# Attention and ternary FFN in one launch: three score quads as float32r products, ten blocks of values one unit later, waits and side steps reordered

## The diff under test

- The quads of key tiles 5, 6 and 7 of the first group are computed from float32r operands: VectorE splits K0 (those tiles) and Q0_with_shift into a rounded part and a remainder (four operations), and TensorE accumulates three products for each head instead of one float32 product.
- Ten blocks of values (HELD_BACK) are multiplied one unit later. The pieces of the first group's values are spread differently over tiles and units.
- The attention outputs are transposed behind units 18 and 22 instead of 12 and 23, the weights behind 15 and 11 instead of 16 and 20 (w_proj first now), the first half of the hidden layer behind 26 instead of 27.
- On VectorE the second part of the first keys is made behind the flag, and the weights are centred and copied ahead of the first output's division.
- Pairs of waits are in another order, and TensorE waits for the keys' second part behind the load of the flag; the wait for the shifted queries stands at the quad.

```diff
@@ -121,7 +121,8 @@
 
 
 
-DONE_BY = {u: [b for b in range(len(BLOCKS)) if (HG * b + HG - 1) // UNIT_BANKS == u] for u in range(len(UNITS))}
+HELD_BACK = (2, 4, 5, 8, 11, 13, 14, 16, 19, 21)
+DONE_BY = {u: [b for b in range(len(BLOCKS)) if (HG * b + HG - 1) // UNIT_BANKS + (b in HELD_BACK) == u] for u in range(len(UNITS))}
 
 
 EXPS = [(first_banks(jt)[run[0]], len(run), first_slots(jt)[run[0]], slice(0, HALF), jt + 1) for jt in range(TILES) for run in first_runs(jt)]
@@ -140,18 +141,19 @@
 UNSHIFTED = FIRST_EXPS[AHEAD]
 
 
-OUT_AT = [12, 23]
+OUT_AT = [18, 22]
 LOW_RANK_AT = 4
+FIRST_SPLIT = 5
 
 
 
 PIECES = [(0, None)] + [(jt, half) for jt in range(1, TILES) for half in range(QN)]
-BEHIND_TILE = [0, 1, 2, 1, 2, 2, 0]
-BEHIND_FIRST_UNIT, BEHIND_RING = 4, 2
-BEHIND_UNIT = {0: 1}
-W_AT = [16, 20]
+BEHIND_TILE = [0, 1, 1, 2, 2, 2, 2]
+BEHIND_FIRST_UNIT, BEHIND_RING = 2, 1
+BEHIND_UNIT = {0: 2}
+W_AT = [15, 11]
 FFN_T_AT = 25
-FFN_H_AT = [27, 29]
+FFN_H_AT = [26, 29]
 WARM_UP = [12, 6]
 
 
@@ -192,6 +194,8 @@
 
         K0, Q0 = sb("K0", [P, T]), sb("Q0", [P, OWN])
         Q0S = sb("Q0_with_shift", [P, OWN])
+        K0P = [sb(f"K0_part{i}", [P, P * (TILES - FIRST_SPLIT)], F32R) for i in range(2)]
+        Q0P = [sb(f"Q0_part{i}", [P, OWN], F32R) for i in range(2)]
         QM0 = sb("QM0", [P, OT, P])
         QM = sb("QM", [P, OT, HG, D, PLACES_OF_CHANNEL])
         KT = sb("KT", [P, GROUPS - 1, T], F32R)
@@ -276,6 +280,7 @@
         s_wc, s_own = sem("s_w_column"), sem("s_first_heads_marked")
         s_xt, s_xc = sem("s_rows_transposed"), [sem(f"s_rows_transposed_copied{i}") for i in range(2)]
         s_k0, s_q0 = sem("s_first_keys"), sem("s_first_queries")
+        s_parts = sem("s_first_keys_and_queries_split")
         s_ks, s_qs = sem("s_k_places"), sem("s_q_places")
         s_moved = [sem(f"s_operands_moved{g}") for g in range(1, GROUPS)]
         s_vz = sem("s_values_cleared")
@@ -481,8 +486,8 @@
             act.wait_ge(s_lw, 32)
             nc.scalar.activation(fbv[:, :], fbv_ps, ACT.Copy, scale=gate_c[:, 0:1]).then_inc(s_factors, 1)
 
+            act.wait_ge(s_clear, 1)
             act.wait_ge(s_bias, 1)
-            act.wait_ge(s_clear, 1)
             for n, (first, banks, at, columns, scored) in enumerate(EXPS):
 
                 act.wait_ge(s_S, scored)
@@ -543,8 +548,8 @@
                 last = nc.tensor.transpose(u_ps[:, P * c:P * (c + 1)], u_sb[:, c, :], ident[:, :])
             last.then_inc(s_lt, 1)
 
+            pe.wait_ge(s_sq, 2)
             pe.wait_ge(s_hw, 1)
-            pe.wait_ge(s_sq, 2)
             for t in range(TILES):
                 last = nc.tensor.matmul(sums_ps[:, H * t:H * (t + 1)], squares[:, P * t:P * (t + 1)], head_w[:, :],
                                         start=True, stop=True)
@@ -562,12 +567,21 @@
             pe.wait_ge(s_lw, 32)
             pe.wait_ge(s_xc[1], 1)
             nc.tensor.matmul(fbv_ps, fbT[:, :], v_sb[:, :], start=True, stop=True).then_inc(s_lt, 1)
+            pe.wait_ge(s_bound, 1)
             pe.wait_ge(s_ident_bf, 1)
-            pe.wait_ge(s_bound, 1)
             nc.tensor.matmul(bounds_ps, bounds[:, :].to_broadcast([P, P]), ident_bf[:, :], start=True, stop=True).then_inc(s_bb, 1)
+            pe.wait_ge(s_k0, 1)
             pe.wait_ge(s_q0, 1)
-            pe.wait_ge(s_k0, 1)
             score_quad(0, Q0).then_inc(s_S, 1)
+
+            def score_quad_split(jt):
+
+                for k, q in ((0, 0), (0, 1), (1, 0)):
+                    for h in range(HG):
+                        rows, at = slice(QUAD_ROWS * h, QUAD_ROWS * (h + 1)), P * (jt - FIRST_SPLIT)
+                        last = nc.tensor.matmul(bank(first_banks(jt)[h]), K0P[k][rows, at:at + P], Q0P[q][rows, :],
+                                                start=(k, q) == (0, 0), stop=(k, q) == (1, 0), tile_position=(QUAD_ROWS * h, 0))
+                return last
 
             def maxima():
 
@@ -666,7 +680,7 @@
                     pe.wait_ge(s_w1, 1)
                 else:
                     pe.wait_ge(s_tern, 2)
-                take_aux((s_wd, i + 1))
+                take_aux((s_wd, 2 - i))
                 for c in range(HC):
                     last = nc.tensor.transpose(aux_ps[:, P * c:P * (c + 1)],
                                                wfc[:, c, :] if i == 0 else wpj[:, P * c:P * (c + 1)], ident[:, :])
@@ -708,12 +722,12 @@
                     take_aux((s_relu, 1 + i))
                     hidden_half(i, aux_ps)
 
-            pe.wait_ge(s_k0, 2)
+            pe.wait_ge(s_flag, 1)
             pe.wait_ge(s_xc[0], 1)
             pe.wait_ge(s_xc[1], 1)
             pe.wait_ge(s_factors, 2)
-            pe.wait_ge(s_flag, 1)
             general = pe.value_load(flag[0:1, 0:1])
+            pe.wait_ge(s_k0, 2)
             score_quad(1, Q0).then_inc(s_S, 1)
             with pe.If(general == 1):
                 maxima()
@@ -724,13 +738,16 @@
 
             pe.wait_ge(s_E, FIRST_EXPS[0] + 1)
             warm_up(WARM_UP[1], o_bank)
-            pe.wait_ge(s_q0, 2)
             for jt in range(AHEAD - 1, TILES - 1):
 
                 pe.wait_ge(s_E, FIRST_EXPS[jt] + 1)
+                if jt + 1 == AHEAD:
+                    pe.wait_ge(s_q0, 2)
                 if jt + 1 == OT:
                     pe.wait_ge(s_k0, 3)
-                score_quad(jt + 1, Q0S).then_inc(s_S, 1)
+                if jt + 1 == FIRST_SPLIT:
+                    pe.wait_ge(s_parts, 4)
+                (score_quad(jt + 1, Q0S) if jt + 1 < FIRST_SPLIT else score_quad_split(jt + 1)).then_inc(s_S, 1)
                 first_values(BEHIND_TILE[jt])
 
 
@@ -902,11 +919,11 @@
             dve.wait_ge(s_sums, 1)
             nc.vector.tensor_reduce(bounds[:, :], sums_ps, AX_X, ALU.max).then_inc(s_bound, 1)
             first_keys(0, slice(0, P))
-            first_keys(0, slice(P, OWN))
             dve.wait_ge(s_bb, 1)
             nc.vector.tensor_reduce(bmax[:, :], bounds_ps, AX_X, ALU.max).then_inc(s_bmax, 1)
             dve.wait_ge(s_bmax, 1)
             nc.vector.tensor_scalar(flag[:, :], bmax[0:1, :], SHIFT_LIMIT, None, ALU.is_gt).then_inc(s_flag, 1)
+            first_keys(0, slice(P, OWN))
             ch.link(nc.vector.tensor_scalar(bneg[:, :], bmax[:, :], -1.03, -1e-3, ALU.mult, ALU.add))
 
             nc.vector.scalar_tensor_tensor(out=shift_all[:, :], in0=bmax[:, :], scalar=SHIFT_LIMIT, in1=bneg[:, :],
@@ -979,6 +996,17 @@
             with dve.If(general == 1):
                 maxima()
 
+            def split_first_group():
+                keys = K0[:, P * FIRST_SPLIT:T]
+                dve.wait_ge(s_k0, 3)
+                nc.vector.tensor_copy(K0P[0][:, :], keys).then_inc(s_parts, 1)
+                dve.wait_ge(s_q0, 2)
+                nc.vector.tensor_copy(Q0P[0][:, :], Q0S[:, :]).then_inc(s_parts, 1)
+                dve.wait_ge(s_parts, 1)
+                nc.vector.tensor_tensor(out=K0P[1][:, :], in0=keys, in1=K0P[0][:, :].bitcast(F32), op=ALU.subtract).then_inc(s_parts, 1)
+                dve.wait_ge(s_parts, 2)
+                nc.vector.tensor_tensor(out=Q0P[1][:, :], in0=Q0S[:, :], in1=Q0P[0][:, :].bitcast(F32), op=ALU.subtract).then_inc(s_parts, 1)
+
             def row_magnitudes():
 
                 dve.wait_ge(s_w, 32)
@@ -1056,7 +1084,7 @@
                 nc.vector.reciprocal(finv[:, tiles], fvar[:, tiles]).then_inc(s_finv, 1)
 
             def copy_weights(i):
-                dve.wait_ge(s_wt, i + 1)
+                dve.wait_ge(s_wt, 2 - i)
                 nc.vector.tensor_copy(W1[:, :] if i == 0 else W2[:, :, :].rearrange("p c n -> p (c n)"), aux_ps).then_inc(s_wd, 1)
 
             def hidden_relu(i):
@@ -1074,14 +1102,15 @@
                                                       in1=X[:, rows, :], op0=ALU.mult, op1=ALU.add)
 
 
+            split_first_group()
             row_magnitudes()
             weight_masks()
             low_rank_copy()
+            centre_weights()
             evacuate(0)
+            copy_weights(1)
+            copy_weights(0)
             add_attention(0)
-            centre_weights()
-            copy_weights(0)
-            copy_weights(1)
             evacuate(1)
             add_attention(1)
             dve.wait_ge(s_fT, 1)
```

## What the kernel has to compute

```python
def _layernorm(x, axis=-1, eps=1e-05):
    ...
def _bitlinear(x, w_latent):
    scale = clip(mean(abs(w_latent), axis=1, keepdims=True), 1e-05, None)
    tern = clip(round(w_latent / scale), -1.0, 1.0)
    return x @ (tern * scale).T
def attention(x):                       # x: (4, 1024, 128), 16 heads of 8
    x = x.reshape(B, T, 16, 8).transpose(0, 2, 1, 3)
    q, k, v = x * rotation, x * entangle, x
    s = einsum('bhid,bhjd->bhij', q, k) / sqrt(8)
    return einsum('bhij,bhjd->bhid', softmax(s), v)   # back to (B, T, 128)
def ffn(x):
    h = _bitlinear(x, w_fc) + gate * (x @ v.T @ fast_b.T @ u.T)     # 512 hidden
    return _bitlinear(relu(h) ** 2, w_proj)
x = inputs
x = x + attention(_layernorm(x))
x = x + ffn(_layernorm(x))
```

## Where the time went without the edit

| | us |
|---|---|
| median of 3 runs | 86.05 (85.80 to 86.09) |
| the profiled execution, slowest core | 85.78 |
| its span on the profile | 84.1 |
| TensorE busy | 76.1 (91%) |
| ScalarE busy | 69.3 (82%) |
| VectorE busy | 38.6 (46%) |
| GpSimd busy | 19.8 (24%) |

### One profiled run, no edit

How to read it: one execution, slowest core, us unless ns; L and a number is a source line. 1 busy time by engine, 2 the same in 40 slices (tenths; PEclk the granted TensorE clock), 3 DMA queues, 4 the chain that set the end, 5 groups by cost and what they waited for, 6 DMA issues and landing times.

```text
span 84.1 us, 1890 instructions; the slowest of 8 cores (83.1 to 84.1 us)
## 1 busy us (share of the span) xinstructions
PE 76.1 (91%) x781; PEld 35.8 (43%) x781; DVE 38.6 (46%) x114; ACT 69.3 (82%) x69; POOL 19.8 (24%) x40
## 2 busy tenths in 40 slices
PE   2997788799999999999978899999999999999960
PEld 1323432123233442261323555645545556567850
DVE  4698999999940000002002089500415605629550
ACT  1957927999999999999999999999998997901620
POOL 5549021065699994000000000000000000000030
PEclk9999999999999999999999999999999999999999
DMA  0829200098897974000000000000000000000004
GB/s 3 233 23 179 89 0 12 0 101 160 172 160 152 144 183 70 0 4 0 0 8 0 0 0 0 8 0 0 0 8 0 0 0 8 0 0 0 0 0 125
DMA packets 3803, 3.87 MB, mean 46 GB/s; under 512 B 1472, under 2 KB 2896, under 8 KB 3792
## 3 DMA queue, kind: packets, MB, share of 16 engines
q1 hardware_dynamic: 3360, 3.39, 22.2%
q10 hardware_dynamic: 432, 0.33, 1.3%
HBM read 1.09 MB, written 0.26 MB: 16 GB/s over the span
## 4 chain that ended last, share of the span: by engine, by line
PE 56%; ACT 22%; DVE 7%; DMA 5%; POOL 2%; issue 2%; PEldq 1%; SPq 0%; DVEq 0%; PEld 0%; ACTq 0%
PE psum L639 26%; ACT E L490 22%; PE psum L620 9%; PE psum L558 8%; DMA X<-in_x 5%; PE psum L682 5%; PE psum L685 3%; POOL rstd L417 2%; PE psum L655 2%; PE psum L671 1%; DVE o_sb L1006 1%; PE psum L678 1%; DVE K L900 1%; DVE XT L892 1%; DVE XN L831 1%
## 5 line engine op out<-in xcount | busy, mean ns | idle before, releaser
L490 ACT ACTIVATE E<-psum 128x1536 f32<-128x1536 f32 (+3 forms) x47 | 55.0, 1297 | 1.3 <-PE psum L620 0.9
L639 PE MATMUL psum<-E,V 128*32 128x256 f32 (+1 forms) x440 | 33.8, 420 | 0.6 <-DVE o_sb L1006 0.5
L639 PEld LDWEIGHTS psum<-E,V 128*32 128x32 f32 x440 | 11.3, 109 | 13.6 <-issue 6.1
L620 PE MATMUL psum<-QT,KT 32*128 32x256 f32 (+1 forms) x160 | 15.6, 360 | 0.6 <-ACT E L490 0.6
L620 PEld LDWEIGHTS psum<-QT,KT 32*128 32x128 f32 x160 | 8.4, 182 | 15.4 <-ACT E L490 12.0
L453 POOL TENSOR_TENSOR y<-projected,X 128x256 f32<-128x256 f32 x1 | 0.7, 729 | 47.9 <-ACT projected L502 47.9
L513 PE MATMUL psum<-warm 128*128 128x512 bf16 x18 | 6.6, 540 | 1.8 <-DVE warm L801 1.5
L558 PE MATMUL psum<-Q_with_shift,K 32*128 32x512 f32 x48 | 6.8, 639 | 0.8 <-ACT E L490 0.6
L1034 DVE COPY low_rank<-psum 128x512 f32<-128x512 f32 x1 | 0.7, 692 | 13.6 <-PE psum L661 13.6
L1006 DVE COPY o_sb<-psum 128x256 f32<-128x256 f32 (+1 forms) x3 | 1.5, 514 | 9.4 <-PE psum L639 9.4
L490 ACT ACTIVATE E<-psum,shift_all 128x512 f32<-128x512 f32 (+1 forms) x4 | 4.1, 1116 | 1.9 <-PEq L723 1.9
(11 more groups left out here) (112 smaller groups left out, 76.9 us busy)
## 6 DMA issues: line engine op xcount, KB each, us to landing
KT<-KS SPq DMA_DIRECT2D x6, 256.0 KB, 4.6
QT<-QS SPq DMA_DIRECT2D x6, 128.0 KB, 4.7
X<-in_x SPq DMA_DIRECT2D x2, 128.0 KB, 3.7
X<-in_x ACTq DMA_DIRECT2D x2, 128.0 KB, 3.9
w_fc<-in_L_ffn_w_fc SPq DMA_DIRECT2D x1, 256.0 KB, 3.9
w_proj<-in_L_ffn_w_proj SPq DMA_DIRECT2D x1, 256.0 KB, 4.9
out<-y SPq DMA_DIRECT2D x1, 128.0 KB, 1.8
out<-y SPq DMA_DIRECT2D x1, 64.0 KB, 1.7
```

The source lines that it names most:

```text
L490: nc.scalar.activation(E[:, at:at + banks, columns], scores[:, :, columns], ACT.Exp, bias=shift_all[:, 0:1] if n < UNSHIFTED else 0.0).the ...
L620: last = nc.tensor.matmul(bank(bank_of(s))[:, width * i:width * (i + 1)], KT[rows, g - 1, P * jt:P * (jt + 1)], QT[rows, g - 1, P * q[0]:P ...
L639: last = nc.tensor.matmul(o_bank[VW * h:VW * (h + 1), columns], V[:, jt, HG * g + h, :], E[:, at, width * i + of_unit.start:width * i + of ...
```

## On the chip

Change in run time: -0.83%.

The changed kernel took 85.13 us (84.98 to 85.32) where the kernel before took 85.96 us in the same comparison: ratio 0.9917, 95% interval 0.9888 to 0.9947, about 0.7 us faster. That is inside the predicted range and on the predicted side, at twice the size of the predicted 0.35 us.

A forecast was written before the change was run, and what follows sets the result against it. ScalarE and TensorE were taken to run almost side by side through the exponentials, TensorE behind at both ends. Head -0.15, float32r quads +0.9 and held blocks -1.1 gave -0.35 us: 85.7 us from 86.05, range 84.8 to 86.8.

The forecast's parts named there:

- The float32r quads: Three first-group quads: twelve 512-column matmuls should take about 1.4 us against 1.1, costing 0.3 us more each, +0.9 us of TensorE.
- off the path: The extra VectorE work, about 2 us, was claimed not to lie on the path that sets the time.
- ScalarE fed with nothing in hand: At the three quads TensorE was claimed to feed ScalarE without reserve, where +0.9 us of TensorE would fall.
- The head: Up to the first exponential: K's second piece behind the flag brings flag, second quad and first exponential some 0.15 us earlier.
- the waits: The reordered pairs of waits were claimed to be worth under 0.1 us.
- The blocks held back: Value blocks waiting behind a score unit instead of an evacuation: up to 1.3 us back, 1.1 us counted.
- two stops of TensorE: Behind two evacuations TensorE was claimed to stop for VectorE, 0.70 us at 45.65 and 0.44 us at 60.73.
- the hand-overs: Counted together with the two evacuation stops in the up to 1.3 us that holding blocks back gives back.
- The strongest way to slower: ScalarE starves behind longer quads (about +0.7 us at the eighth), never recovers, TensorE's saved stops become idle: 86.6 us.

## Review

### Why the direction was right and the terms were not

The kernel became about 0.7 us faster by the times and 0.53 us by the pieces of the traces, for two reasons that were each shown by undoing them: three quads that take TensorE 0.90 us instead of 1.07 while ScalarE is fed from hand to mouth (with float32 quads again the exponentials take 0.52 us longer and the kernel is level with the one before, ratio 1.0006), and a head that reaches the first exponential 0.33 to 0.37 us earlier (with the head as before the ratio is 0.9981). The blocks of values multiplied one unit later, which the prediction made the main gain, brought 0.28 us net by the traces (with none held back the ratio is 0.9980).

**The float32r quads: wrong sign, and the largest miss.** The prediction charged +0.3 us for each, +0.9 us in all. It took twelve matmuls of 256 columns that spanned 0.73 us and doubled them for 512 columns. But such a stretch holds a fixed part. With two, three and four products a quad held TensorE 0.67, 0.90 and 1.13 us, from its start to the start of the values behind it: 0.23 us for each round of four matmuls of 512 columns, and 0.2 us once, at the change from the scores to the values. Scaling 0.73 us multiplied that part as well; besides, those twelve were two units of three heads each, which is four short rounds and not three. The kernel before had two groups of different length, with the same work behind them, that part the terms:

```profile
67.56 0.51 PE L620 MATMUL psum<-QT,KT 32*128 32x256 f32 x6
67.99 1.13 PE L682 MATMUL psum<-fT,W 128*128 128x256 f32 x4
...
70.72 1.13 PE L682 MATMUL psum<-fT,W 128*128 128x256 f32 x4
```

Six matmuls are two rounds of 256 columns and hold TensorE 0.43 us; the twelve that start at 70.05 us are four rounds and hold it 0.67 us: 0.12 us a short round, thus 0.24 us a round of 512 columns, and 0.19 us once. Three full rounds come to 0.91 us, below the 1.07 us of a float32 quad. Measured: 0.90 against 1.07, 0.17 us each, 0.5 us in all, and all of it reached ScalarE, as the 0.52 us show that come back with float32 quads. The four splitting operations on VectorE end 1.2 us before TensorE starts the first of these quads, which waits for nothing; that they lie off the path was right. The Trainium skill states, in FP8 and Floating Point Precision, TensorE Precision Notes, that a true float32 product is made in four passes through the array. This case agrees roughly: the quad with four float32r products took 1.13 us, a float32 quad 1.07. The Trainium skill also says, in TensorEngine Tiling (Array Packing), Key Properties, that a change of the tiling mode drains TensorE while the tiles of one mode work independently. The numbers of this case fit that: 0.2 us once a quad, and 0.23 us for a whole round of four heads; that the 0.2 us are the drain is not shown, as no run has such rounds without the change of mode.

**ScalarE fed with nothing in hand: right.** The prediction said that TensorE sets the pace at the tiles of the first group. The gaps of ScalarE in the first 14.97 us of exponentials were 0.41 us before, 0.07 us after, and 0.36 us with float32 quads. From there on one unit of exponentials follows another at 1.33 us but for a few waits, and what the quads won is kept: 0.52 us at exponential number 16, counted from 0, and 0.52 us at the end of the last.

**The head: right mechanism, half the size.** The prediction gave 0.15 us to the keys' second part behind the flag and under 0.1 us to the waits. With the keys alone put back the way from the last transpose to the first exponential grew from 3.54 to 3.72 us (0.18 us; the flag alone came 0.23 us later); with the waits put back as well it grew by another 0.15 us, to 3.87. So the keys were about right, and the waits, which the sum left out, gave nearly as much. One part of the waits can be read: TensorE's load of the flag starts 0.14 us behind the end of the flag's instruction in the kernel before (11.68 to 11.82 us) and 0.03 us behind it after (11.53 to 11.56 us), where the wait for the flag stands first of four and not last of five; that is 0.11 of the 0.15 us. How the rest spreads over the other pairs was not parted.

**The blocks held back: the stops were the wrong thing to count.** The prediction took two stops of TensorE behind VectorE's copies of an output out of the chain, 0.70 and 0.44 us, up to 1.3 us with the hand-overs, and expected 1.1 us back. These are the lengths of the copies and not of TensorE's stops, as TensorE had a score unit to compute meanwhile:

```profile
45.51 0.50 PE L620 MATMUL psum<-QT,KT 32*128 32x256 f32 x6
45.65 0.69 DVE L1006 COPY o_sb<-psum 128x512 f32<-128x512 f32 x1 [7.33 <-PE psum L639]
46.48 1.07 PE L639 MATMUL psum<-E,V 128*32 128x256 f32 x16 [0.47 <-DVE o_sb L1006]
```

A score unit holds TensorE 0.43 us when nothing is waited for (44.08 to 44.51 us), and here the block starts 0.97 us behind it, so the first stop was 0.54 us; the second, 60.59 to 61.21 us, was 0.19. And the first stop cost the exponentials only 0.35 us (exponential number 32, counted from 0, starts 1.68 instead of 1.33 us behind the one ahead of it). With no block held back that stop was filled anyway, by the moved transposes of w_proj (44.88 to 45.47 us), though the block behind them then delayed the same exponential by 0.40 us. The second did not go away: in the changed kernel TensorE starts the output transposes 0.62 us behind the score unit (59.89 to 60.51 us), just as it started the block before (60.59 to 61.21). Against that, two of the ten held blocks do harm. Block 2 comes to stand between the low-rank product and the next score, and the exponentials lose 0.55 us from number 24 to number 27 (4.55 us for three units instead of 4.00). Block 21 comes to stand behind the wait for unit 30, so that the values end 1.45 instead of 1.12 us behind the last exponential. With only these two returned to their own units the traces are shorter by 0.75 us (ratio 0.9877). The other eight are worth 1.03 us by the traces against none held (60.15 + 1.51 against 59.51 + 1.12): near the predicted 1.1, but spread: 0.38 us of it shows at exponential 32, 0.64 us at the last one, and 0.39 us in how soon behind it the values end. So they do not act at the two stops alone. By the kernel's program order five of the eight would otherwise stand in the units of the weight transposes, the output transposes and the first half of the hidden layer, together with that work ahead of a score; that this is how they act fits the wait of 0.79 us which ScalarE has behind the hidden layer when none is held back, but no block of the eight was tried alone.

**The strongest way to slower** was that ScalarE starves behind longer quads. The quads were not longer, and it did not come about.

**Why the sum still fell on the right side.** -0.15 + 0.9 - 1.1 was a small difference of two large terms, and that it came out on the right side was luck: each was wrong by 0.8 us or more in opposite directions (+0.9 against -0.5, -1.1 against -0.3). What stays open: the effects of the parts do not add up. Head, float32r quads and held blocks together would give 0.33 + 0.52 + 0.28 = 1.13 us by undoing each, and the whole change gives 0.53. The rest of it, the values' new distribution over tiles and units and the moved transposes, must take about 0.6 us when the other parts are there, or the parts overlap. This was not tried by itself. The trace of the kernel with no block held back says where it goes: its exponentials are 0.62 us ahead of the kernel before at number 24 and 0.57 us at number 32, but 0.23 us at number 43 and 0.27 us at the last, and its values end 0.39 us later behind the last exponential. So the loss is in the second half, where the moved transposes and the hidden layer are, and not at the values spread over the first tiles. That the timed 0.7 us are more than the 0.53 us of the pieces is within the interval.

### What to carry to other kernels

Cost a changed group of matmuls as a number of rounds plus one fixed part, from two groups of different length in the trace, and never by scaling one; here that decides the sign. Where two engines run side by side, price a stop of one by the delay of the other's next instruction, not by the piece in the chain: a copy that the chain showed as 0.70 us stopped TensorE for 0.54 us and delayed the exponentials by 0.35. And when blocks are moved by a list, look at each place by itself: eight of ten gave a microsecond here, the other two took three quarters of it back.

### What the runs showed of the hardware

- Three float32r products of 32 rows x 512 columns for four heads hold TensorE 0.90 us, one float32 product of the same size 1.07 us; a round of four such float32r matmuls (one for each head) costs 0.23 us, at a granted clock of 1.00 (2.4 GHz).
- A group of row-tiled scores (32*128 in the lines) with column-tiled values (128*32) behind it costs 0.2 us once beside its rounds, however many these are (0.67, 0.90, 1.13 us for two, three and four).
- The order of the waits alone, with nothing else moved, was worth 0.15 us between the last transpose and the first exponential (3.87 against 3.72 us in the median of the cores).
- Exponentials of 1536 columns that follow each other without a wait start 1.33 us apart. At a gap shown as 0.24 us one started 1.78 us behind the one ahead of it and the next two 1.42 and 1.35 us apart, so that everything behind it came 0.55 us later.
